# A fused conv-mixer and mixture-of-experts block in fp32: norm statistics turned by VectorE in 32x32 blocks, a square root for the first group, and a new order of the steps

**Trace summary.** How to read it: one execution, slowest core, us unless ns; L and a number is a source line. 1 busy time by engine, 2 the same in 40 slices (tenths; PEclk the granted TensorE clock), 3 DMA queues, 4 the chain that set the end, 5 groups by cost and what they waited for, 6 DMA issues and landing times.

```text
span 163.7 us, 3294 instructions
## 1 busy us (share of the span) xinstructions
PE 148.7 (91%) x1119; PEld 59.2 (36%) x1119; DVE 111.1 (68%) x292; ACT 95.7 (58%) x186; POOL 83.2 (51%) x150
## 2 busy tenths in 40 slices
PE   6989999999999977999999997968988999999940
PEld 2453445535554354343435332223232222222210
DVE  1755966787899985798998489973647943445360
ACT  1561488078733778883958845745556577563520
POOL 7640650453208304176821955624749455789960
PEclk9999999999999999999999999999999999999998
DMA  3801600000000006930002980202980028920004
GB/s 100 197 9 15 165 28 0 2 6 2 0 4 0 0 8 185 242 89 2 4 0 99 232 186 7 62 4 94 238 194 0 11 61 223 236 59 0 4 0 128
DMA packets 9658, 11.87 MB, mean 72 GB/s; under 512 B 4130, under 2 KB 7594, under 8 KB 9642
## 3 DMA queue, kind: packets, MB, share of 16 engines
q1 hardware_dynamic: 8448, 11.05, 27.6%
q10 hardware_dynamic: 1194, 0.61, 1.3%
HBM read 10.48 MB, written 1.18 MB: 71 GB/s over the span
## 4 chain that ended last, share of the span: by engine, by line
PE 58%; DVE 21%; SPq 7%; issue 6%; ACT 4%; DMA 1%; POOL 1%; DVEq 0%; ACTq 0%
PE pe L1163 10%; PE pe L1148 8%; PE pe L1036 5%; PE pm L1148 5%; PE pm L1036 5%; PE pm L1163 4%; DVE bcc L662 3%; PE pr L1099 3%; PE pm L1046 2%; DVE tmp L929 2%; PE pm L1075 2%; PE pr L1086 2%; PE pm L1054 2%; ACT hid L635 2%; PE pr L1108 1%
## 5 line engine op out<-in xcount | busy, mean ns | idle before, releaser
L462 POOL TENSOR_TENSOR acc<-acc,tmp 128x256 f32<-128x256 f32 x54 | 38.3, 734 | 13.6 <-DVE tmp L929 12.8
L635 ACT ACTIVATE hid<-pe,b1T 128x512 f32<-128x512 f32 x48 | 30.2, 681 | 11.6 <-PE pe L1148 11.5
L929 DVE SCALAR_TENSOR_TENSOR tmp<-pe,b2T,gates 128x512 f32<-128x512 f32 x24 | 17.9, 748 | 16.4 <-PE pe L1163 16.4
L1148 PE MATMUL pe<-fst,w 64*128 64x512 f32 x96 | 26.7, 631 | 1.0 <-ACT hid L635 0.9
L1163 PE MATMUL pe<-hid,w 128*32 128x512 f32 x192 | 25.5, 601 | 0.7 <-DVE tmp L929 0.7
L1036 PE MATMUL pm<-pad,wT 64*128 64x512 f32 x108 | 25.2, 601 | 0.0
L662 DVE SCALAR_TENSOR_TENSOR bcc<-bcp,cw_bc,bcc 128x256 f32<-128x256 f32 x32 | 16.2, 505 | 0.9
L444 POOL TENSOR_TENSOR rg<-ge,halves 128x8 f32<-128x8 f32 x4 | 6.6, 1654 | 18.8 <-DVE ge L882 18.8
L407 POOL TENSOR_TENSOR r<-ve,halves 128x8 f32<-128x8 f32 x4 | 6.9, 1723 | 15.6 <-DVE ve L786 15.6
L1036 PEld LDWEIGHTS pm<-pad,wT 64*128 64x128 f32 x108 | 9.8, 185 | 11.2 <-issue 10.3
L635 ACT ACTIVATE hid<-pm,b1T 128x512 f32<-128x512 f32 x16 | 10.1, 684 | 6.3 <-PE pm L1148 5.6
(11 more groups left out here) (225 smaller groups left out, 238.3 us busy)
## 6 DMA issues: line engine op xcount, KB each, us to landing
gates<-cwd SPq DMA_DIRECT2D x32, 256.0 KB, 6.0
xin<-in_x_dram SPq DMA_DIRECT2D x7, 128.0 KB, 3.0
out_dram<-acc SPq DMA_DIRECT2D x6, 128.0 KB, 2.4
w<-in_L_ffn_W_dram SPq DMA_DIRECT2D x2, 256.0 KB, 4.0
w<-in_L_ffn_W_dram ACTq DMA_DIRECT2D x1, 256.0 KB, 4.0
xin<-in_x_dram ACTq DMA_DIRECT2D x1, 128.0 KB, 2.7
cwd<-cwS SPq DMA_DIRECT2D x4, 32.0 KB
out_dram<-acc ACTq DMA_DIRECT2D x2, 64.0 KB, 2.4
```

What stands on the lines that cost most here:

```text
L462: ins = pool.tensor_tensor(acc[p][:, half], (x2 if e == 0 else acc)[p][:, half], tmp[ln][e % 2][:, half], ALU.add)
L635: act.activation(hid[ln][e % 2][:, q, :], expert_banks(g)[q][:], ACT.Gelu, bias=b1T[:, e:e + 1]).then_inc(hid_in[ln].sem, 1)
L929: dve.scalar_tensor_tensor(out=tmp[ln][e % 2][:, half], in0=bank[:, half], scalar=b2T[:, e:e + 1], in1=gates[p][:, e, half], op0=ALU.add, ...
L1148: ins = pe.matmul(expert_banks(g)[q][:], w1[half, e, :], fst[p][half, :], start=True, stop=True)
```

**Old kernel.**

| what | us |
|---|---|
| median of 3 runs | 165.59 (165.59 to 166.17) |
| the profiled execution, device time | 165.56 |
| its span, first to last instruction | 163.7 |
| TensorE busy with matmuls | 148.7 |
| VectorE busy | 111.1 |
| ScalarE busy | 95.7 |
| GpSimd busy | 83.2 |

**Reference program.**

```
u   = (x - mean_c(x)) / sqrt(var_c(x) + 1e-6)            # over the 64 channels of a token
zxbcdt = u @ W_in.T                                      # z 128, x/B/C 160, dt 8
xBC = silu(depthwise_conv3x3(xBC, conv_w) + conv_b)
dt  = softplus(dt + dt_bias);  dA = dt * exp(A_log)
KV  = B.T @ (xs * dA)                                    # per image and head
y   = (C @ KV + xs * D) * silu(z)
x   = x + (norm(y) * ln_g + ln_b) @ W_out.T              # norm over 128
t   = (x - mean) / sqrt(var + 1e-5)
probs = softmax(t @ gate_w + gate_b);  weights = top 2 of 8
x   = x + sum_e weight_e * (gelu(t @ W1[e] + b1[e]) @ W2[e] + b2[e])
```

**Modification.** Five things are changed.

1. In all three norms the copy by ScalarE (`se`, `stc`, `s2e`) and TensorE's transposes (`tr`, `stt`, `t2`) are gone. TensorE sums over strided tokens (`every`), so that VectorE can turn each 32x32 block straight out of PSUM with one `dve.transpose`. That is 12 ScalarE copies and 20 TensorE transposes less. VectorE's copies of 144, 8 and 16 columns become block transposes of 256, 128 and 256 columns. The router's raw logits are read from the turned tile.
2. Group 0's -0.5 power on GpSimd is a square root on ScalarE (`sr`) with a reciprocal and a widening copy on VectorE (`rw`); `rx0` is gone. Its plain sums (`sx`) don't wait for the dt columns, which are summed by themselves (`dt`, `dt1`).
3. Loads stand in another order: the B/C/dt weights (`wbd`) move from ScalarE's queue to SyncE's, the second half of group 1's input from SyncE's to ScalarE's behind `sq0`, `wxz_raw` ahead of `cw_x`. The tap products are two steps (`tpa`, `tpb`), their transposes `tTa`, `tTb`, and ScalarE copies eight of the ten tiles of `wT`.
4. Centring `w1` is done in four matmuls on tiles of 64x64 in one step (`wa`). Halves of `w1` change places for some partitions (`place`).
5. `PLAN` is laid out anew; 11 `busy` steps are left. The last expert's two weightings come ahead of the two last additions.

```diff
 PLAN = """
-busy0 busy0 busy0 busy0 busy0 busy0 busy0 busy0 sq0 busy0 tb0 busy0 tap0 tw0 busy0 ta0 busy0 busy0 sm0 busy0 se0
+busy0 busy0 busy0 busy0 busy0 busy0 sq0 sx0 twc0 sm0 busy0 busy0 busy0 ve0 busy0 busy0 tb0 wa0 sr0 tpa0 tw0 rw0
...
+        def place(e, q):
+            return (e + E // 2 * q) % E
+        def every(t, k):
+            return t[:].rearrange("p (j k t) -> p k j t", k=TJ, t=BC)[:, k]
...
             load(0, (0,))
+            sp.dma_start(wxz_raw[:, 1], twice(W_in[0:DI, :])).then_inc(d_proj, 16)
             sp.dma_start(cw_x[:], cw_v[0:DI, :]).then_inc(d_proj, 16)
-            sp.dma_start(wxz_raw[:, 1], twice(W_in[0:DI, :])).then_inc(d_proj, 16)
             sp.dma_start(w1[0:C, :, :], W1.rearrange("e c f -> c e f")).then_inc(d_w1, 16)
-            load(1)
+            sp.dma_start(wbd_raw[:], twice(W_in[2 * DI:2 * DI + BC + NH, :])).then_inc(d_wbd, 16)
+            load(1, (0,))
...
             act.dma_start(xin[0][C:2 * C, :].rearrange("c (b l) -> c b l", b=2), x_v[0, 1]).then_inc(d_x[0], 16)
-            act.dma_start(wbd_raw[:], twice(W_in[2 * DI:2 * DI + BC + NH, :])).then_inc(d_wbd, 16)
...
+                elif step == "sr":
+                    act.wait_ge(var_eps.sem, var_eps.at(0, 4))
+                    act.activation(sd[:], ve[0][:], ACT.Sqrt).then_inc(i_sd, 1)
...
                     c = var_eps
-                    dve.wait_ge(stat1_t.sem, stat1_t.at(g, 1))
-                    dve.tensor_copy(t1[p][:], b1[:, 0:2 * P].rearrange("p (m j r) -> p m j r", m=2, r=BC)
-                                    [:, :, :, 0:2 + 2 * E]).then_inc(c.sem, 1)
+                    dve.wait_ge(stat1.sem, stat1.at(g, 1))
+                    dve.transpose(t1[p][:].rearrange("p m j r -> p (m j r)"), b0[:, 0:2 * P]).then_inc(c.sem, 1)
...
+                elif step == "rw":
+                    dve.wait_ge(i_sd, 1)
+                    dve.reciprocal(r1[0][:], sd[:]).then_inc(rstd.sem, 1)
+                    dve.wait_ge(rstd.sem, rstd.at(0, 1))
+                    dve.tensor_copy(r1w[0][:].rearrange("p (t c) -> p t c", c=C), bcast(r1[0], C)).then_inc(wide.sem, 1)
...
-                elif step in ("wa", "wb"):
+                elif step == "wa":
                     pe.wait_ge(d_w1, 32)
                     pe.wait_ge(i_pool, 14)
...
+                    for n in range(2):
+                        for r in range(2):
+                            rows_r, out_r = slice(C * r, C * r + C), slice(C * (r ^ n), C * (r ^ n) + C)
+                            ins = pe.matmul((pr[1], pm[2])[r][out_r, :], centring[rows_r, rows_r],
+                                            w1[rows_r, E // 2 * n:E // 2 * n + E // 2, :].rearrange("p e f -> p (e f)"),
+                                            start=True, stop=True)
+                    ins.then_inc(i_w1_ps, 1)
...
+                elif step == "sx":
+                    pe.wait_ge(d_x[0], 32)
+                    pe.wait_ge(i_pool, POOL_LN)
+                    for k in range(TJ):
+                        pe.matmul(b0[BC * k:BC * k + BC, 0:P], sums[:, 0, :], every(xin[0], k), start=True, stop=True)
...
-                elif step == "tr":
-                    pe.wait_ge(stat1_in.sem, stat1_in.at(g, 1))
...
                 elif step == "bd":
                     pe.wait_ge(normed.sem, normed.at(g, 1))
                     if g == 0:
-                        pe.wait_ge(i_w1, 1)
                         pe.wait_ge(i_act, 4)
+                        pe.wait_ge(i_w1, 2)
...
+                    if step + str(g) == LAST_WEIGH:
+                        dve.wait_ge(summed[ln].sem, summed[ln].at(0, E - 1))
+                        for k, (bank, half) in enumerate(parts):
                             dve.wait_ge(gated[ln].sem, gated[ln].at(0, E + k))
-                            dve.wait_ge(summed[ln].sem, summed[ln].at(0, E - 1))
                             dve.tensor_tensor(acc[p][:, half], acc[p][:, half], tmp[ln][e % 2][:, half],
                                               ALU.add).then_inc(summed[ln].sem, 1)
```

More of the change, by code:

```diff
@@ L952, in steps @@
                                  ident[0:BC + NH, 0:BC + NH]).then_inc(i_pe, 1)
-                elif step == "tT":
-                    for n in range(TAPS + 1):
-                        if n in (0, 4):
-                            pe.wait_ge(i_dve, 5 if n == 0 else 6)
+                elif step in ("tTa", "tTb"):
+                    part = range(0, 4) if step == "tTa" else range(4, TAPS + 1)
+                    pe.wait_ge(i_pool, 2)
+                    pe.wait_ge(i_tap, 3 if step == "tTa" else 4)
+                    for n in part:
                         src = wxz[:, 1].rearrange("p r c -> p (r c)") if n == TAPS else taps[:, n, :]
@@ L1096, in steps @@
                         for q in range(2):
-                            k = 2 * m + q
-                            for j in range(TJ):
-                                ins = pe.matmul(pr[1][BC * j:BC * j + BC, 0:P], onesd[:, k, :], t[p][:, q, P * j:P * j + P],
-                                                start=(k == 0), stop=(k == 3))
+                            n = 2 * m + q
+                            for k in range(TJ):
+                                ins = pe.matmul(pr[1][BC * k:BC * k + BC, 0:P], onesd[:, n, :], every(t[p][:, q, :], k),
+                                                start=(n == 0), stop=(n == 3))
                     ins.then_inc(stat.sem, 1)
-                elif step == "stt":
-                    pe.wait_ge(stat_in.sem, stat_in.at(g, 1))
-                    pe.transpose(pr[1][:, 0:P], st[p][:], ident[:]).then_inc(stat_t.sem, 1)
                 elif step == "rbg":
@@ L1113, in steps @@
                     for m, src in enumerate((x2[p], sq2[p])):
-                        for j in range(TJ):
-                            ins = pe.matmul(pr[0][BC * j:BC * j + BC, P * m:P * m + P], sums[:, 2 * (1 - m), :],
-                                            src[:, P * j:P * j + P], start=True, stop=True)
+                        for k in range(TJ):
+                            ins = pe.matmul(pr[0][BC * k:BC * k + BC, P * m:P * m + P], sums[:, 2 * (1 - m), :],
+                                            every(src, k), start=True, stop=True)
                     ins.then_inc(stat2.sem, 1)
-                elif step == "t2":
-                    pe.wait_ge(stat2_in.sem, stat2_in.at(g, 1))
-                    for m in range(2):
-                        ins = pe.transpose(pr[0][:, 2 * P + P * m:2 * P + P * m + P], s2[p][:, m, :], ident[:])
-                    ins.then_inc(stat2_t.sem, 1)
                 elif step == "rb2":
```

248 lines of the change are left out of this document (126 added, 122 removed).

**Predicted.** TensorE, busy 91% of the span, was taken as the bound, with VectorE nearly a second from 70 to 90. Gains 1.2 + 3.0 + 0.6 + 1.1 = 5.9 from 165.56 gave 159.7 us; 8-in-10 range 157.0 to 163.0.

**Outcome.**

| | before | changed |
|---|---|---|
| median of the runs, us | 165.78 (165.56 to 167.24) | 160.90 (160.43 to 161.07) |
| the profiled execution, us | 165.56 | 161.06 |
| its span, us | 163.7 | 158.8 |

What follows compares the result with a forecast made beforehand.

Steps and rivals of the forecast that it cites:

- the bounds of the terms: Head -0.7 to +0.9, half to twice the new waits 1.5 to -3, no gain in the tail: 157.5 to 162.6 us.
- the terms from `bd0` to `z0`: From `bd0` at 14.9: `bd` 0.55, two convolution steps 5.55, `rb1` 0.5, `xs` 0.7, so `z0` starts at 21.8.
- The head: Up to the start of `z0`: first convolution at 11.3, not 13.09, `z0` at 21.8 against 23.01; gain 1.2 us.
- TensorE's work: After `z0`: transposes `tr`, `stt` and `t2` go, 3.4 us, `nT` (0.4) moves in, strided sums cost nothing; gain 3.0 us.
- Idle time: TensorE's waits after `z0`: some go, new ones come, together 6.4 in place of 6.98; gain 0.6 us.
- group 3's `sm`: New TensorE wait of 0.9 us there, for a `kvc2` that stands behind `gst1` on VectorE.
- the last `d`: At the end the last two `d` stand in one lane; the wait ahead is 0.95 in place of 0.37 us.
- The rival with covered idle time: After `z0`: the new order covers nearly all idle time, 3 rather than 6.4 us, giving 156.3 us; chance 0.17.
- The tail: From the start of the last `d`: group 2's sums end earlier, 5.8 in place of 6.9; gain 1.1 us.
- VectorE isn't the bound: Rival judged: VectorE becomes the bound in the middle, TensorE's 2 us there are returned and 1 more, 162.7 us; chance 0.15.
- Slow transposes: VectorE's block transposes run at the reciprocal's rate, 2.2 us for 256 columns, giving 168.3 us; chance 0.06.
- the change doesn't shorten the path: Reordered loads hold the head and the plan's new waits eat the rest, giving 165.2 us; chance 0.04.

**Why the prediction was right, and where not.**

**Sign, size and range** were right: 160.9 lies in 157.0 to 163.0, 1.2 us above the forecast. Four of the five terms came within 0.7 us each; the errors in the head, the idle time, the tail and around the span all went one way, and the busy time the other, so that the sum is nearer than its parts. Two places of the working don't add up: the bounds of the terms, added, give 157.3 to 164.5 and not 157.5 to 162.6, and the terms from `bd0` to `z0` give 22.2; 21.8 holds because `rb1` runs beside `xs`, as it did.

**The head (1.2, measured 0.93)** was right by two errors that nearly cancel. The landing of `cw_x` was taken over from a trace in which the queues carried less at that moment: `w1`'s half on ScalarE was issued at 2.79, now at 2.13, and the third load of SyncE landed 1.4 us later. In the two kernels with `wbd_raw` back, `twc` started at 5.62 and 5.66, in the two with `cw_x` first and nothing else moved in the queues at 6.88 and 6.85; so the places of `wbd_raw` and of ScalarE's half of `w1` in the queues are a good part of the cause. The spread of a landing with the same loads, 1 us, is nearly of that size, and 0.7 us against the kernel before is left without a cause. In the kernel with the two loads swapped the other load was late, so it isn't `cw_x` itself. Against that, `wa` cost 1.01 and not 1.8, because four quarters run together, not two. The square root was worth nothing that the times show: in the changed kernel `rb` (10.20) follows the first taps' transposes without idle time, so the statistics were not what it waited for.

**TensorE's work (3.0, measured 3.64).** As a count it was near; strided sums cost nothing that shows. Busy time isn't only work, though: the same transposes, 3.4 us by their rows, are 2.4 us of busy time in one pair of kernels and 4.3 in the other. A step counts with its whole record where a wait follows it and only up to the next start where none does (`rb` at 33.78: 0.65, and the next step starts 0.49 later), so more waits make more busy time. That fits both numbers; whether it is all of the difference wasn't found out. **But the step that failed is the argument around it.** The prediction says "If TensorE had slack these would be worth nothing; it has 5%", and took the 3.4 us of transposes as gained by themselves. The transposes alone gave 0.3 us: TensorE's busy time fell by 2.4 and its waits rose by 2.05. A 95% busy engine isn't the bound in each stretch. Of 1.88 us gained by 122, 1.48 were lost in the next 5, where group 3's first `u` waits for a chain over several engines with the router's operations on VectorE in it. The shorter chain and the new list make the gain together; in the forms that were tried neither brought it alone.

**Idle time (0.6 gained, measured 0.64 lost; 1.2 us, the largest miss of a term).** The walk through the list found two of the new places (group 3's `sm`, the last `d`) and their sizes to 0.25 and 0.1. Of two others, the 0.65 between `xt1` and `y` of group 0 came at half its size (0.33 at 26.98), and the 1.5 where VectorE is nearly full didn't come (TensorE is idle for 0.14 us from 70 to 90). And it missed the waits at 116.38 (0.87) and 128.04 (0.83), which stand in the same kinds of place as before: one lane, behind its statistics or its routing. Removing the one at `sm` moved it only. The rival with covered idle time (156.3) falls by that.

**The tail (1.1, measured 0.97)** was right with its cause: with the old last steps the kernel takes 1.1 us more, and the trace shows the store's queue.

**The rivals.** VectorE isn't the bound: 5.1 us more on it cost 1.0, and the stretch from 70 to 90 became emptier. Slow transposes are refuted by 0.44 us. That the change doesn't shorten the path is false for the whole, though it is nearly true of the block transposes alone.

**What to carry to other kernels.**

Work taken off the engine that is busy 95% of the time isn't time gained until it is shown that the engine, and not a chain of several engines with that work in its gaps, sets the pace of each stretch. A shorter chain and the order of the steps have to be changed together: the order decides whether the chain's time is used, and an order planned for a short chain was costly with a long one, 13.7 us here with the steps where I put them. A gain can also be lost in one place, which only the trace, followed step by step against the other kernel's, shows. And a landing time of a small load holds only for the traffic it was measured in; when two loads changed places here, the other one was late.
